# Banks, places and pairs in the mixed stage: a third PSUM bank for the routed rows, one and then two for the first head's items

## The chip, the cores and the metric

The kernel runs on one core of a Trainium2 chip. Its time is the device time of one launch, in microseconds (us); lower is better.

## The reference

One token block `x` of 2048 x 128 is normalised, and the output is `x + s * g`:

```python
xn = layernorm(x)
q, k, v = heads(xn @ w_qkv.T)                       # 16 heads of 64
q = q * cos + rotate_half(q) * sin + fenc           # k likewise
s = softmax(q @ k.T * 64 ** -0.5) @ v @ w_out.T + b_out
p = softmax(xn @ router_w + router_b)               # 64 experts, the best 8, renormalised
routed = sum_e cw_e * (silu(xn @ w1_e + b1_e) @ w2_e + b2_e)     # hidden size 32 each
shared = sum_i silu(xn @ sw1_i + sb1_i) @ sw2_i + sb2_i          # two of hidden size 256
g = silu(routed + shared)
```

## The kernel before

The work has three stages. In the first (to about 56 us) the tokens are normalised and turned, the router is evaluated and the shared experts are computed. The second, from 56 to about 183 us, computes the 64 routed experts. The third is attention: 16 heads in 8 pairs, a steady loop that takes the rest of the time.

**The routed stage.** The 64 experts of hidden size 32 form 16 slices of 128 hidden units; the tokens form 4 chunks of 512. A slice of a chunk is called a row here: 64 rows, and the text numbers the last 48 of them by their block B, 0 to 47, and the 16 before them -16 to -1. One row passes through five steps. TensorE's `up` (three matmuls, high and low halves) writes a PSUM bank; ScalarE's `silu_routed` works in that bank; VectorE's `weigh` multiplies it with the routing weight into `hid`; ScalarE's `high_weighed` makes the high half; GpSimd's `low_hidden` the low half; TensorE's `down`, four rows later, adds it into `ps_y`. Buffers of `hid` and its halves are four deep. Two banks, `ps_h[:, n % 2, 0, :]`, hold the `up` results, so `up` of row n waits (`hid_ready`) for `weigh` of row n-2. ScalarE's order is `silu(n+1)`, then `high(n)`.

**The mixed blocks.** In blocks 0 to 47 the kernel also prepares the first head with `items`: four projections `proj` (q and k of 512 tokens, three matmuls), four `v` items, and `max` items (score tiles of which VectorE takes the row maximum). Hand-written tables say which block holds which: `PROJ_BLOCK`, `V_BLOCK`, `MAX_BLOCK`. TensorE runs `up`, the item, then `down` in each block; VectorE `weigh`, then the item's part (`aux`). Items use the two banks `ps_h[:, k % 2, 1, :]`; item k waits for the release (`aux_free`) of item k-2's bank; from item `RING` on they use three banks of `ps_a`, which is the space of `ps_y`.

**After a projection.** VectorE writes `turn1` and `turn2` (lines 1033 and 1035); SP moves `turn2` to `swapped` with four transfers; four blocks after the projection VectorE's `rope_add` makes two sums (1055, 1057); ScalarE's `high_part` follows in the sixth block, and GpSimd's `low_part` (1263) after `low_hidden` of the seventh. SP then moves halves to `km` and `qm` (371, 374). The first `max` item, in block 22, needs chunks 0 and 1; the 13th, in block 36, needs chunk 3. SP's queue is in the order swap 0, load of `w_in`, swaps 1 and 2, `move_keys(0)`, swap 3, `move_keys(1)`, `move_keys(2)`, `move_rest`. Single tasks hang on blocks too: `chunk_scale` in blocks 0 to 3, `split_cw` in 5 and 9, `turn_gate` and `keep_gate` in blocks 6 and 7, 22 and 23, 38 and 39; and in block -5 TensorE waits for `bound_diag`.

Of the kernel before, what the change touches and what calls it, by code (L numbers as in the profile page):

```python
# [111 lines left out]
MIXED = 3 * NBR  # L112
PROJ_BLOCK = (4, 11, 18, 25)
V_BLOCK = (7, 14, 21, 28)
MAX_BLOCK = 22
TURN_BLOCK = 43
# [54 lines left out]
def program(nc, x, w_head, wqkv_all, wf, bf, four, cos, sin, w_out, b_out, rw, rb, w1, b1, w2, b2, sb2,  # L171
            eye, out):
    ctx = ExitStack()
    with ctx:
# [153 lines left out]

        def aux_bank(k):

            return ps_h[:, k % 2, 1, :] if k < RING else ps_a[:, k % 3, :]

        def aux_before(k):

            if k < RING:
                return max(k - 1, 0)
            return k - 2 if k >= RING + 3 else 0

# [109 lines left out]
        def _(pe):  # L448
# [7 lines left out]
            def aux(it, k, g, hn, wo_count, turned):  # L456


                kind = it[0]
                dst = aux_bank(k)  # L460
                if k == RING:
                    pe.wait_ge(gate_done, 3)
                if aux_before(k) > 0:
                    pe.wait_ge(aux_free, on_dve(aux_before(k)))
                    if ORDER[aux_before(k) - 1][0] == "turn_o":
                        pe.wait_ge(ot_copied, TURNED[aux_before(k)])
                if kind == "max":
# [73 lines left out]
            def up(tc, j, n):  # L541

                if n >= 2:
                    pe.wait_ge(sil_ready, min(n - 1, SHARED))
                if n >= SHARED + 2:
                    pe.wait_ge(hid_ready, n - SHARED - 1)
                c = slice(j * P, (j + 1) * P)
                tok = bass.ts(tc, 512)
                mm3(ps_h[:, n % 2, 0, :], w1_hi[:, c], w1_lo[:, c], x_hi[:, tok], x_lo[:, tok]).then_inc(h_ready, 1)

# [52 lines left out]
            for j in range(NBR):  # L603
                up(0, j, SHARED + j)
                if j < DOWN:
                    down(NQ - 1, NB - DOWN + j, SHARED - DOWN + j)
                else:
                    if j == DOWN:
                        down_b2(0)
                    down(0, j - DOWN, SHARED + j - DOWN)  # L610
                if j == 8:
                    pe.wait_ge(bound_ready, 1)
                    nc.tensor.transpose(ps_h[0:5, 0, 1, 0:P], bound[:, 0:5], eye_sb[:]).then_inc(bound_turned, 1)
# [129 lines left out]
        def _(act):  # L743
# [101 lines left out]
            for c in range(NQ):  # L845
                for j in range(NBR):
                    n = c * NBR + SHARED + j
                    silu_routed(j, n)
                    if n > SHARED:
                        high_weighed(n - 1)  # L850
                    if c > 0 and j == 4:
                        silu_gate(c - 1)
                    B = (c - 1) * NBR + j
                    if B - 6 in PROJ_BLOCK:
                        high_part(PROJ_BLOCK.index(B - 6), 0, True)
                    if B == V_BLOCK[-1] + 6:
                        high_weights(1)
# [67 lines left out]
        def _(dve):  # L925
# [213 lines left out]
            for B in range(MIXED):  # L1139
# [86 lines left out]
        def _(pool):  # L1226
# [176 lines left out]
```

## Time and profile before

| | us |
|---|---|
| median of 3 runs | 1377.32 (1375.56 to 1377.73) |
| the profiled execution | 1377.63 |
| its span, first to last instruction | 1375.8 |
| routed stage in it, TensorE from block -16 to the last `down` | about 58.9 to 183 |

The span is the profile's clock for all rows below: times in a row are us from its start. Idle time in brackets behind a row is that of the engine just before the instruction, with what ended it. A matmul's length is its whole passage, so two that follow each other overlap; their starts tell the rate.

### The profile page before, as it was taken

What the parts mean: (1) busy time and instruction counts of PE and PEld (TensorE: products, weight loads), DVE (VectorE), ACT (ScalarE), POOL (GpSimd) and SP (SyncE); (2) the same over time, 40 slices, a digit from 0 to 9 for tenths busy, and PEclk for the clock granted to TensorE, in tenths of its full rate; (3) what the DMA queues carried; (4) which work ended last, traced back from release to release, by engine and by line L of the source; (5) the groups of instructions that cost most, each with busy time, mean ns of one, the idle gap of its engine ahead of it and who ended that gap; (6) DMA issues with size and microseconds to landing.
All of it is one profiled execution on the core that took longest, in us unless ns stands there. A gap on an engine that the chain in (4) does not pass through costs nothing.

```text
span 1375.8 us, 41839 instructions
## 1 busy us (share of the span) xinstructions
PE 1319.1 (96%) x17363; PEld 864.1 (63%) x17363; DVE 1190.7 (87%) x2139; ACT 1201.8 (87%) x1916; POOL 1154.7 (84%) x1191
## 2 busy tenths in 40 slices
PE   6988999999999999999999999999999999999997
PEld 3766655666666666666666666666656666666665
DVE  6786788898989898988999898989898899989883
ACT  5865688998999989998999899998999899989997
POOL 5866779897989889888989798988988898979866
PEclk8999999999999999999999999999999999999999
DMA  5101102020212112020202020211112020203101
GB/s 192 40 11 31 39 17 68 14 70 7 53 27 52 32 35 51 24 59 17 69 17 66 10 63 15 53 31 47 39 30 53 18 68 18 66 10 73 33 2 32
DMA packets 38876, 56.82 MB, mean 41 GB/s; under 512 B 9184, under 2 KB 20864, under 8 KB 38016
## 3 DMA queue, kind: packets, MB, share of 16 engines
q1 hardware_dynamic: 38688, 54.16, 15.7%
q8 instruction: 137, 2.24, 0.7%
q14 instruction: 51, 0.42, 0.1%
HBM read 11.01 MB, written 1.05 MB: 9 GB/s over the span
## 4 chain that ended last, share of the span: by engine, by line
PE 57%; POOL 14%; ACT 13%; DVE 9%; issue 5%; DMA 1%; SPq 0%; POOLq 0%; ACTq 0%; DVEq 0%
PE ps_s L660 10%; PE ps_s L661 10%; PE ps_a L475 10%; POOL pl L1291 8%; PE ps_o L688 5%; PE ps_o L687 5%; PE ps_o L685 5%; ACT ph L865 5%; ACT pf L873 3%; DVE max_p L1022 3%; ACT ps_s L876 3%; POOL turn L1271 2%; POOL swapped L1269 2%; PE ps_a L498 2%; POOL qk_lo L1263 1%
## 5 line engine op out<-in xcount | busy, mean ns | idle before, releaser
L1291 POOL TENSOR_TENSOR pl<-pf,ph 128x512 f16<-128x512 f32 x640 | 731.3, 1160 | 136.8 <-ACT pf L873 132.7
L1022 DVE TENSOR_REDUCE max_p<-ps_a 128x1 f32<-128x512 f32 x1007 | 677.2, 682 | 94.0 <-PE ps_a L475 81.6
L865 ACT ACTIVATE ph<-ps_s 128x1024 f16<-128x1024 f32 x512 | 530.3, 1036 | 88.9 <-PE ps_s L661 84.3
L685 PE MATMUL ps_o<-v,ph 128*128 128x65 f16 x4096 | 447.2, 192 | 1.2 <-POOL pl L1291 1.0
L687 PE MATMUL ps_o<-v,ph 128*128 128x64 f16 x4096 | 447.8, 193 | 0.0
L688 PE MATMUL ps_o<-v,pl 128*128 128x65 f16 x4096 | 446.3, 192 | 0.0
L685 PEld LDWEIGHTS ps_o<-v,ph 128*128 128x128 f16 x4096 | 380.2, 96 | 66.8 <-POOL pl L1291 1.8
L687 PEld LDWEIGHTS ps_o<-v,ph 128*128 128x128 f16 x4096 | 376.1, 96 | 68.8
L660 PE MATMUL ps_s<-qm,km 128*128 128x512 f16 x1024 | 387.4, 378 | 11.0 <-DVE pl L1159 9.8
L661 PE MATMUL ps_s<-qm,km 66*128 66x512 f16 x1024 | 389.3, 380 | 0.0
L475 PE MATMUL ps_a<-km,qm 128*128 128x512 f16 x1007 | 382.1, 379 | 0.0
L688 PEld LDWEIGHTS ps_o<-v,pl 128*128 128x128 f16 x4096 | 377.3, 98 | 0.0
L873 ACT ACTIVATE pf<-ps_s 128x512 f32<-128x512 f32 x640 | 374.5, 611 | 0.0
L1159 DVE TENSOR_TENSOR pl<-ps_s,ph 128x512 f16<-128x512 f32 x384 | 261.4, 681 | 20.1 <-ACT ps_s L876 17.0
L876 ACT ACTIVATE ps_s<-ps_s 128x512 f32<-128x512 f32 x384 | 239.7, 624 | 0.0
L475 PEld LDWEIGHTS ps_a<-km,qm 128*128 128x128 f16 x1007 | 98.9, 98 | 132.1 <-DVE max_p L1022 16.8
L660 PEld LDWEIGHTS ps_s<-qm,km 128*128 128x128 f16 x1024 | 99.3, 97 | 89.6 <-DVE pl L1159 35.1
L1253 POOL TENSOR_TENSOR hid_lo<-hid,hid_hi 128x512 fp32r<-128x512 f32 x80 | 107.4, 1355 | 37.1 <-ACT hid_hi L836 35.3
L661 PEld LDWEIGHTS ps_s<-qm,km 66*128 66x128 f16 x1024 | 98.8, 96 | 53.9
L1271 POOL TENSOR_TENSOR turn<-turn,swapped 128x512 f32<-128x512 f32 x60 | 76.1, 1268 | 4.7
L1269 POOL TENSOR_TENSOR swapped<-swapped,fenc 128x512 f32<-128x512 f32 x60 | 76.3, 1271 | 0.4 <-DMA swapped<-turn 0.2
L1263 POOL TENSOR_TENSOR qk_lo<-turn,qk_hi 128x512 f16<-128x512 f32 x64 | 74.2, 1159 | 2.0 <-ACT qk_hi L791 2.0
(191 smaller groups left out, 1406.9 us busy)
## 6 DMA issues: line engine op xcount, KB each, us to landing
swapped<-turn SPq DMA_DIRECT2D x256, 64.0 KB, 2.1
km<-qk_hi SPq DMA_DIRECT2D x32, 128.0 KB, 2.4
qm<-qk_hi SPq DMA_DIRECT2D x32, 128.0 KB, 2.4
qm<-qk_lo SPq DMA_DIRECT2D x32, 128.0 KB, 2.4
km<-qk_hi SPq DMA_DIRECT2D x64, 64.0 KB, 2.0
qm<-qk_hi SPq DMA_DIRECT2D x16, 256.0 KB, 3.5
km<-qk_lo SPq DMA_DIRECT2D x16, 256.0 KB, 4.1
w_sb<-w SPq DMA_DIRECT2D x2, 1024.0 KB, 6.7
```

The lines of the kernel that those rows point to most:

```text
L475: last = mm(dst, qm1[a][:, q0:q0 + P], km1[a][:, kc * 512:(kc + 1) * 512], start=True, stop=True)
L660: mm(dst, km1[a][:, kt], qm1[a][:, q], start=True, stop=False)
L661: last = mm(dst, km2[a][0:DH + 2, kt], qm2[a][0:DH + 2, q], start=False, stop=True)
L685: mm(dst[:, 0:OW], ph[:, L % 4, c], v_sb[a][:, kt, 0:OW], start=(kt == 0 and qt == 0), stop=False, skip_group_check=True)
L687: mm(dst[:, 0:DH], ph[:, L % 4, c], v_sb[a][:, kt, VW - DH:VW], start=False, stop=False, skip_group_check=True)
L688: last = mm(dst[:, 0:OW], pl[:, L % 4, c], v_sb[a][:, kt, 0:OW], start=False, stop=(kt == NT - 1), skip_group_check=True)
L865: nc.scalar.activation(ph[:, L % 4, :].rearrange("p (i q) -> p i q", i=2), ps_s[:, L % 2, :, :], ACT.Exp, scale=SCALE)\
L873: nc.scalar.activation(pf[:, n % PF, :], ps_s[:, L % 2, i, :], ACT.Exp, scale=SCALE).then_inc(exp_pool, 1)
L876: nc.scalar.activation(ps_s[:, L % 2, 0, :], ps_s[:, L % 2, 0, :], ACT.Exp, scale=SCALE).then_inc(exp_dve, 1)
L1022: V.tensor_reduce(max_p[:, U % 2, qt, kc:kc + 1], src, AX.X, ALU.max).then_inc(aux_free, 1)
L1159: V.tensor_tensor(pl[:, L % 4, 0:QC], ps_s[:, L % 2, 0, :], ph[:, L % 4, 0:QC], ALU.subtract).then_inc(pl_dve, 1)
L1291: G.tensor_tensor(pl[:, L % 4, c], pf[:, n % PF, :], ph[:, L % 4, c], ALU.subtract).then_inc(pl_pool, 1)
```

## The change

Routed rows rotate over three banks, m % 3 of (`[1, 0]`, `[0, 0]`, `[0, 1]`), so `up` of row n waits for `weigh` of row n-3. The third is taken from the items: those before block `MAX_BLOCK` (seven: four projections, three `v`) all use the bank `[1, 1]`, each waiting for the item before it; those from there to `RING` alternate between `ps_a[:, 0, :]` and `[1, 1]`. Projections move from blocks 4, 11, 18, 25 to 2, 8, 14, 21, `v` items from 7, 14, 21, 28 to 4, 10, 17, 26, and the first `max` item from 22 to 23. The pair of rope sums is split: first sum in the fourth block after the projection, second in the fifth; `high_part` and `low_part` come in the seventh and eighth. The number of instructions that compute is the same.

```diff
-PROJ_BLOCK = (4, 11, 18, 25)
-V_BLOCK = (7, 14, 21, 28)
-MAX_BLOCK = 22
+PROJ_BLOCK = (2, 8, 14, 21)
+V_BLOCK = (4, 10, 17, 26)
+MAX_BLOCK = 23
...
+TWO = len([it for work in AT_BLOCK[:MAX_BLOCK] for it in work])
+def item_bank(k):
+    if k < TWO:
+        return 3
+    return (0, 3)[(k - TWO) % 2] if k < RING else k % 3
+LAST_OF = [0, 0, 0, 0]
+BEFORE = []
+for _k in range(len(ORDER)):
+    BEFORE.append(LAST_OF[item_bank(_k)])
+    LAST_OF[item_bank(_k)] = _k + 1
...
         def aux_bank(k):
-            return ps_h[:, k % 2, 1, :] if k < RING else ps_a[:, k % 3, :]
+            return ps_h[:, 1, 1, :] if item_bank(k) == 3 else ps_a[:, item_bank(k), :]
+        def routed_bank(m):
+            return (ps_h[:, 1, 0, :], ps_h[:, 0, 0, :], ps_h[:, 0, 1, :])[m % 3]
...
+                if k == TWO:
+                    pe.wait_ge(gate_done, 1)
-                if aux_before(k) > 0:
-                    pe.wait_ge(aux_free, on_dve(aux_before(k)))
+                if BEFORE[k] > 0:
+                    pe.wait_ge(aux_free, on_dve(BEFORE[k]))
...
             def up(tc, j, n):
-                if n >= 2:
-                    pe.wait_ge(sil_ready, min(n - 1, SHARED))
-                if n >= SHARED + 2:
-                    pe.wait_ge(hid_ready, n - SHARED - 1)
+                if n == SHARED:
+                    pe.wait_ge(sil_ready, SHARED)
+                elif 2 <= n < SHARED:
+                    pe.wait_ge(sil_ready, n - 1)
+                if n >= SHARED + 3:
+                    pe.wait_ge(hid_ready, n - SHARED - 2)
...
-                    if B - 6 in PROJ_BLOCK:
-                        high_part(PROJ_BLOCK.index(B - 6), 0, True)
+                    if B - 7 in PROJ_BLOCK:
+                        high_part(PROJ_BLOCK.index(B - 7), 0, True)
...
                 if B - 4 in PROJ_BLOCK:
-                    rope_add(PROJ_BLOCK.index(B - 4))
+                    rope_first(PROJ_BLOCK.index(B - 4))
+                if B - 5 in PROJ_BLOCK:
+                    rope_second(PROJ_BLOCK.index(B - 5))
...
-                if B - 7 in PROJ_BLOCK:
-                    low_part(PROJ_BLOCK.index(B - 7), 0)
+                if B - 8 in PROJ_BLOCK:
+                    low_part(PROJ_BLOCK.index(B - 8), 0)
```

Line numbers of the changed kernel are some 12 to 22 higher. VectorE from block 0's `weigh` on, before (`hid` is `weigh`, `fenc` is `chunk_scale`, `turn` the projection's part):

```order
L1065 TENSOR_TENSOR hid<-ps_h,cwx 128x512 [waits low_ready,sil_ready,ld_pos]
L1079 TENSOR_SCALAR fenc<-fenc,rope_scale 128x512
L1065 TENSOR_TENSOR hid<-ps_h,cwx 128x512 [waits low_ready,sil_ready]
L1079 TENSOR_SCALAR fenc<-fenc,rope_scale 128x512
L1065 TENSOR_TENSOR hid<-ps_h,cwx 128x512 [waits low_ready,sil_ready]
L1079 TENSOR_SCALAR fenc<-fenc,rope_scale 128x512
L1065 TENSOR_TENSOR hid<-ps_h,cwx 128x512 [waits low_ready,sil_ready]
L1079 TENSOR_SCALAR fenc<-fenc,rope_scale 128x512
L1065 TENSOR_TENSOR hid<-ps_h,cwx 128x512 [waits low_ready,sil_ready]
L1033 SCALAR_TENSOR_TENSOR turn<-ps_h,rope_scale,cos_sb 128x512 [waits aux_ready]
L1035 SCALAR_TENSOR_TENSOR turn<-ps_h,rope_scale,sin_sb 128x512
L1065 TENSOR_TENSOR hid<-ps_h,cwx 128x512 [waits low_ready,sil_ready]
```

And in the changed kernel, from the same instruction:

```order
L1085 TENSOR_TENSOR hid<-ps_h,cwx 128x512 [waits low_ready,sil_ready,ld_pos]
L1099 TENSOR_SCALAR fenc<-fenc,rope_scale 128x512
L1085 TENSOR_TENSOR hid<-ps_h,cwx 128x512 [waits low_ready,sil_ready]
L1099 TENSOR_SCALAR fenc<-fenc,rope_scale 128x512
L1085 TENSOR_TENSOR hid<-ps_h,cwx 128x512 [waits low_ready,sil_ready]
L1099 TENSOR_SCALAR fenc<-fenc,rope_scale 128x512
L1050 SCALAR_TENSOR_TENSOR turn<-ps_h,rope_scale,cos_sb 128x512 [waits aux_ready]
L1052 SCALAR_TENSOR_TENSOR turn<-ps_h,rope_scale,sin_sb 128x512
L1085 TENSOR_TENSOR hid<-ps_h,cwx 128x512 [waits low_ready,sil_ready]
L1099 TENSOR_SCALAR fenc<-fenc,rope_scale 128x512
L1085 TENSOR_TENSOR hid<-ps_h,cwx 128x512 [waits low_ready,sil_ready]
L1057 CAST v<-ps_h 128x4x64 [waits aux_ready]
```

The projection's two instructions moved from behind block 4's `weigh` to behind block 2's, and the `v` pair to behind block 4's.

TensorE in block 4 of the kernel before, `up`, then the item (a projection), which waits for the split weights alone:

```order
L452 MATMUL ps_h<-x_hi,w_hi 128x512 [waits hid_ready,sil_ready]
L453 MATMUL ps_h<-x_hi,w_lo 128x512
L454 MATMUL ps_h<-x_lo,w_hi 128x512
L452 MATMUL ps_h<-xh,w_hi 128x512 [waits w_split]
L453 MATMUL ps_h<-xh,w_lo 128x512
```

In the changed kernel block 4 holds `v`, twelve short matmuls of which five are shown:

```order
L464 MATMUL ps_h<-x_hi,w_hi 128x512 [waits hid_ready]
L465 MATMUL ps_h<-x_hi,w_lo 128x512
L466 MATMUL ps_h<-x_lo,w_hi 128x512
L464 MATMUL ps_h<-w_hi,xh 128x64 [waits aux_free]
L465 MATMUL ps_h<-w_hi,xl 128x64
L466 MATMUL ps_h<-w_lo,xh 128x64
L464 MATMUL ps_h<-w_hi,xh 128x64
L465 MATMUL ps_h<-w_hi,xl 128x64
```

The item now waits for `aux_free`, the release of the projection two blocks earlier; `up` waits for one `weigh` fewer.

GpSimd before, from the rows of the routed stage on (`hid_lo` is `low_hidden`, `qk_lo` is `low_part`; the 28 rows are the 16 ahead of block 0 and blocks 0 to 11):

```order
L1253 TENSOR_TENSOR hid_lo<-hid,hid_hi 128x512 [waits high_routed] x28
L1263 TENSOR_TENSOR qk_lo<-turn,qk_hi 128x512 [waits hi_done]
L1253 TENSOR_TENSOR hid_lo<-hid,hid_hi 128x512 [waits high_routed] x7
L1263 TENSOR_TENSOR qk_lo<-turn,qk_hi 128x512 [waits hi_done]
L1253 TENSOR_TENSOR hid_lo<-hid,hid_hi 128x512 [waits high_routed] x7
L1263 TENSOR_TENSOR qk_lo<-turn,qk_hi 128x512 [waits hi_done]
L1253 TENSOR_TENSOR hid_lo<-hid,hid_hi 128x512 [waits high_routed] x7
L1263 TENSOR_TENSOR qk_lo<-turn,qk_hi 128x512 [waits hi_done]
```

And in the changed kernel:

```order
L1275 TENSOR_TENSOR hid_lo<-hid,hid_hi 128x512 [waits high_routed] x27
L1285 TENSOR_TENSOR qk_lo<-turn,qk_hi 128x512 [waits hi_done]
L1275 TENSOR_TENSOR hid_lo<-hid,hid_hi 128x512 [waits high_routed] x6
L1285 TENSOR_TENSOR qk_lo<-turn,qk_hi 128x512 [waits hi_done]
L1275 TENSOR_TENSOR hid_lo<-hid,hid_hi 128x512 [waits high_routed] x6
L1285 TENSOR_TENSOR qk_lo<-turn,qk_hi 128x512 [waits hi_done]
L1275 TENSOR_TENSOR hid_lo<-hid,hid_hi 128x512 [waits high_routed] x7
L1285 TENSOR_TENSOR qk_lo<-turn,qk_hi 128x512 [waits hi_done]
```

The four `low_part` moved from behind blocks 11, 18, 25 and 32 to behind 10, 16, 22 and 29.

## Rows read from the trace of the kernel before

**Rows 1.** The page: busy time of each engine.
```profile
PE 1319.1 (96%) x17363; PEld 864.1 (63%) x17363; DVE 1190.7 (87%) x2139; ACT 1201.8 (87%) x1916; POOL 1154.7 (84%) x1191
```

**Rows 2.** Busy PE, PEld, DVE, ACT, POOL, 57 to 183 us; clock, DMA, GB/s.
```profile
57.00:183.00 126.00, 113.06 (x513) 81.16 (x511) 101.00 (x158) 83.28 (x138) 89.61 (x72) 0.96 0.09 22
```

**Rows 3.** TensorE in order of time: start, length, line, idle time before.
```profile
73.35 0.47 PE L452 MATMUL ps_h<-x_hi,w_hi 128*128 128x512 f32 x1 [1.92 <-DVE hid L1065]
...
84.15 0.47 PE L452 MATMUL ps_h<-x_hi,w_hi 128*128 128x512 f32 x1 [1.58 <-DVE hid L1065]
...
104.96 0.47 PE L452 MATMUL ps_h<-x_hi,w_hi 128*128 128x512 f32 x1 [2.10 <-DVE hid L1065]
...
118.79 0.47 PE L452 MATMUL ps_h<-x_hi,w_hi 128*128 128x512 f32 x1 [1.13 <-DVE hid L1065]
...
129.81 0.59 PE L475 MATMUL ps_h<-km,qm 128*128 128x512 f16 x1 [2.95 <-DMA qm<-qk_lo]
...
149.83 0.47 PE L452 MATMUL ps_h<-x_hi,w_hi 128*128 128x512 f32 x1 [1.44 <-DVE hid L1065]
...
158.80 0.38 PE L475 MATMUL ps_h<-km,qm 128*128 128x512 f16 x1 [1.54 <-DMA km<-qk_hi]
```

**Rows 4.** TensorE's busy time and mean granted clock in three stretches.
```profile
72.00:78.00 6.00, 4.65 (x14) 0.72 0.00 0
105.00:111.00 6.00, 6.00 (x19) 0.72 0.09 21
129.00:135.00 6.00, 5.19 (x21) 0.72 0.03 7
```

**Rows 5.** TensorE in order of time, steady blocks.
```profile
95.79 1.05 PE L566 MATMUL ps_y<-eye_sb,gate_t 128*128 128x128 f32 x8
...
97.38 0.20 PE L452 MATMUL ps_h<-w_hi,xh 128*128 128x64 f16 x1
...
97.74 0.48 PE L452 MATMUL ps_y<-hid_hi,w_hi 128*128 128x512 f32 x1
...
99.90 0.39 PE L452 MATMUL ps_h<-x_hi,w_hi 128*128 128x512 f32 x1
...
101.30 0.39 PE L452 MATMUL ps_h<-x_hi,w_hi 128*128 128x512 f32 x1
...
108.56 0.52 PE L452 MATMUL ps_h<-x_hi,w_hi 128*128 128x512 f32 x1
```

**Rows 6.** The same columns as rows 2, before and after block 12.
```profile
78.50:108.50 30.00, 26.12 (x118) 18.93 (x117) 28.37 (x51) 19.48 (x32) 21.57 (x16) 0.95 0.05 13
108.50:126.00 17.50, 16.37 (x90) 12.44 (x89) 11.19 (x17) 12.92 (x22) 14.07 (x12) 0.99 0.13 31
```

**Rows 7.** VectorE in order of time.
```profile
77.95 0.69 DVE L1065 TENSOR_TENSOR hid<-ps_h,cwx 128x512 f32<-128x512 f32 x1 [2.24 <-ACT ps_h L805]
...
86.19 0.42 DVE L1011 SCALAR_TENSOR_TENSOR w_lo<-w_in,wmax,w_hi 128x192 f16<-128x192 f32 x1
...
93.29 0.73 DVE L1033 SCALAR_TENSOR_TENSOR turn<-ps_h,rope_scale,cos_sb 128x512 f32<-128x512 f32 x1
93.95 0.73 DVE L1035 SCALAR_TENSOR_TENSOR turn<-ps_h,rope_scale,sin_sb 128x512 f32<-128x512 f32 x1
...
100.86 1.67 DVE L1055 TENSOR_TENSOR swapped<-swapped,fenc 128x512 f32<-128x512 f32 x1
102.57 1.64 DVE L1057 TENSOR_TENSOR turn<-turn,swapped 128x512 f32<-128x512 f32 x1
...
131.04 0.68 DVE L1055 TENSOR_TENSOR swapped<-swapped,fenc 128x512 f32<-128x512 f32 x1
```

**Rows 8.** VectorE's busy time in two stretches.
```profile
86.61:91.26 4.65, 4.60 (x7) 1.00 0.01 2
91.26:104.74 13.48, 13.10 (x19) 1.00 0.11 27
```

**Rows 9.** GpSimd: the second low part.
```profile
124.35 1.16 POOL L1263 TENSOR_TENSOR qk_lo<-turn,qk_hi 128x512 f16<-128x512 f32 x1
```

More of the change, by code:

```diff
@@ L329, in aux_bank @@
         def aux_bank(k):
-            return ps_h[:, k % 2, 1, :] if k < RING else ps_a[:, k % 3, :]
[L333 to L337, printed above, removed]
+            return ps_h[:, 1, 1, :] if item_bank(k) == 3 else ps_a[:, item_bank(k), :]
+        def routed_bank(m):
+            return (ps_h[:, 1, 0, :], ps_h[:, 0, 0, :], ps_h[:, 0, 1, :])[m % 3]
         block = ctx.enter_context(nc.Block())
@@ L460, in aux @@
                 dst = aux_bank(k)
+                if k == TWO:
+                    pe.wait_ge(gate_done, 1)
                 if k == RING:
                     pe.wait_ge(gate_done, 3)
-                if aux_before(k) > 0:
-                    pe.wait_ge(aux_free, on_dve(aux_before(k)))
-                    if ORDER[aux_before(k) - 1][0] == "turn_o":
-                        pe.wait_ge(ot_copied, TURNED[aux_before(k)])
+                if BEFORE[k] > 0:
+                    pe.wait_ge(aux_free, on_dve(BEFORE[k]))
+                    if ORDER[BEFORE[k] - 1][0] == "turn_o":
+                        pe.wait_ge(ot_copied, TURNED[BEFORE[k]])
                 if kind == "max":
@@ L541, in up @@
             def up(tc, j, n):
-                if n >= 2:
-                    pe.wait_ge(sil_ready, min(n - 1, SHARED))
-                if n >= SHARED + 2:
-                    pe.wait_ge(hid_ready, n - SHARED - 1)
+                if n == SHARED:
[4 more added lines that the diff above has]
+                    pe.wait_ge(hid_ready, n - SHARED - 2)
                 c = slice(j * P, (j + 1) * P)
                 tok = bass.ts(tc, 512)
-                mm3(ps_h[:, n % 2, 0, :], w1_hi[:, c], w1_lo[:, c], x_hi[:, tok], x_lo[:, tok]).then_inc(h_ready, 1)
+                bank = routed_bank(n - SHARED) if n >= SHARED else ps_h[:, n % 2, 0, :]
+                mm3(bank, w1_hi[:, c], w1_lo[:, c], x_hi[:, tok], x_lo[:, tok]).then_inc(h_ready, 1)
             def down(tc, j, n):
@@ L612, in _ @@
                     pe.wait_ge(bound_ready, 1)
-                    nc.tensor.transpose(ps_h[0:5, 0, 1, 0:P], bound[:, 0:5], eye_sb[:]).then_inc(bound_turned, 1)
+                    nc.tensor.transpose(ps_h[0:5, 1, 1, 0:P], bound[:, 0:5], eye_sb[:]).then_inc(bound_turned, 1)
                 if j == 11:
@@ L803, in silu_routed @@
                 act.wait_ge(h_ready, n + 1)
-                bank = ps_h[:, n % 2, 0, :]
+                bank = routed_bank(n - SHARED)
                 nc.scalar.activation(bank, bank, ACT.Silu, bias=b1_sb[:, j:j + 1]).then_inc(sil_ready, 1)
@@ L1049, in aux, with rope_first @@
                         V.tensor_tensor(s_acc[:, t, :], src, s_acc[:, t, :], ALU.add).then_inc(aux_free, 1)
-            def rope_add(c):
+            def rope_first(c):
                 dve.wait_ge(swap_done[c % 2], 4 * DMA * (c // 2 + 1))
@@ L1055, in rope_add, with rope_second @@
                 V.tensor_tensor(swapped[:, c % 2, :], swapped[:, c % 2, :], fenc[:, c * 512:(c + 1) * 512], ALU.add).then_inc(rope_a, 1)
+            def rope_second(c):
                 dve.wait_ge(rope_a, c + 1)
@@ L1064, in weigh @@
                 dve.wait_ge(low_ready, n - 3)
-                V.tensor_tensor(hid[:, j % 4, :], ps_h[:, n % 2, 0, :], cwx[:, t], ALU.mult).then_inc(hid_ready, 1)
+                V.tensor_tensor(hid[:, j % 4, :], routed_bank(n - SHARED), cwx[:, t], ALU.mult).then_inc(hid_ready, 1)
             def keep_gate(tc):
@@ L1094, in bound_diagonal @@
                 dve.wait_ge(bound_turned, 1)
-                link(V.tensor_reduce(bound[0:5, 5:6], ps_h[0:5, 0, 1, 0:P], AX.X, ALU.max))
+                link(V.tensor_reduce(bound[0:5, 5:6], ps_h[0:5, 1, 1, 0:P], AX.X, ALU.max))
                 V.tensor_scalar(diag[0:5, 0:5], eye_sb[0:5, 0:5], bound[0:5, 5:6], None, ALU.mult).then_inc(bound_diag, 1)
```

## The prediction

> **What bounds the kernel now.** The page first: TensorE is busy for 96% of the span [rows 1]. Most of the span is attention, which the change doesn't touch, so what it can win lies in the routed stage. There TensorE is busy for 113.06 of 126 us at a mean clock of 0.96 [rows 2]: 12.9 us idle, in a stage whose every row passes TensorE twice. Its instructions in order of time give the places [rows 3]: it waits for `weigh` 1.92 us in block -5, 1.58 in block 0, 2.10 in block 11, 1.13 in block 18, 1.44 in block 32, and for transfers to `qm` and `km` 2.95 in block 22 and 1.54 in block 36; together 12.66. After three of these seven, the 1.92, the 2.10 and the 2.95, the granted clock drops to the lower level, 1.2 GHz; each of three stretches of 6 us around them has a mean of 0.72 [rows 4], so each loses 0.28 x 6 = 1.7 us. None of 1.58 and below was followed by such a fall. Floor of what is lost: 12.66 + 3 x 1.7 = 17.8 us.
>
> Who is late differs by place. From 78.5 to 108.5 us VectorE is busy for 28.37 of 30 us [rows 6]: there the stage goes at VectorE's pace, and a bank more moves TensorE's waits without shortening VectorE's work. Elsewhere a single burst (the sums of `rope_add`) or a transfer is late, and there a bank or an earlier projection takes the wait away.
>
> A block without an item costs TensorE 1.40 us (99.90 to 101.30), a group of three matmuls 0.70; a projection is such a group, 0.65 to 0.70; a `v` item 0.36 (97.38 to 97.74); `turn_gate` about 0.8 (95.79 to the `up` that lies 0.79 ahead of 97.38) [rows 5].
>
> **The change, part by part.**
>
> *Block -5 (three banks).* `up` there waits for `weigh` of block -7 (two before) behind `split_cw`; with three banks it needs the row before that, which is done. TensorE runs on to the end of the block, about 1.4 us, and then meets the wait for `bound_diag`, which VectorE issues just after the same late `weigh`: by the start at 73.35, which is 0.2 after that `weigh`, it is ready at about 73.7. So 1.92 becomes about 1.2, and I take it that no fall follows, as none followed 1.13 to 1.58. The `weigh` that stands at 77.95 [rows 7] then comes when the order of ScalarE and VectorE allows it, about 75.7: gain 2.3. If the clock does fall, 0.6.
>
> *Block 0 to 12 (VectorE's pace, and one bank for the items).* I measure both kernels from the end of the split weights, 86.19 + 0.42 = 86.61 [rows 7], to `up` of block 12. Before: 108.56 [rows 5] less 86.61 = 21.95, with the wait of 2.10 and its fall in it. After: the first projection runs at once in block 2, but VectorE comes to it only behind two `chunk_scale` more. Two rows and a third with their scales take 4.65 us [rows 8] and the projection's two instructions 1.32 (two starts 0.66 apart, [rows 7]): the bank is free 6.0 us after the split. TensorE has less to do before it stands at `v` in block 4: the projection and four groups, 3.5. It waits about **2.4 us** there, where the kernel before waits for nothing. Then VectorE has, up to the end of the second projection, what it had from 91.26 to 104.74 without the last `weigh` (the same gate copy, `split_cw`, `v`, rope pair and one projection): 13.48 less 0.6 and some of 0.38 idle, 12.6. TensorE needs `v` 0.36, the two bias matmuls 0.47, `turn_gate` 0.8 and 13 groups, 10.7, before it stands at the second `v` in block 10: a second new wait of **1.9 us**. To `up` of block 12 it is `v`, a `down` and block 11, 2.5, and 0.2 for hand-overs. Sum 6.0 + 12.6 + 2.5 + 0.2 = 21.3: gain 0.7. But a wait of 2.4 us is longer than two that were followed by a fall, so I count one fall. It costs 1.7 on TensorE; VectorE has some rows in hand, so 1.1 of it reaches the path, and with TensorE later the second wait shrinks below 1.6, so that no second fall is counted. Net: -0.4.
>
> *Blocks 12 to 21.* VectorE has slack here, 11.19 busy of 17.5 us [rows 6]. The pair of sums behind the 1.13 is split and a third row is in hand: gain 1.1. Projections and `v` items change places, their number up to the end of the stage is the same.
>
> *Block 22 or 23 (transfers).* The second `low_part` ends at 124.35 + 1.16 = 125.51 [rows 9], and the first `max` starts at 129.81: 4.3 us for SP's four transfers and their landing. It now follows row 16 instead of 18, and the item is in block 23 instead of 22. GpSimd finishes a row when TensorE is about three blocks further on, so from there four blocks with a projection, bias matmuls and an `up` lie ahead, 7.4 us, against 1.16 + 4.3: some 2 us to spare. SP's queue isn't in the way: swap 2 comes from block 14, swap 3 from block 21, behind these four. Gain 2.95, and the fall after it, 1.7.
>
> *Blocks 25 to 36.* The last pair of sums: 1.44 before. Now VectorE has `max` and the first sum in block 25, `v` and the second in block 26, and two `max` items further on TensorE needs a bank that it is late with; I leave 1.1 of wait and take 0.3. The 1.54 in block 36: the fourth `low_part` comes three blocks earlier, at least 4.2 us. Gain 1.5.
>
> *Hidden.* `high_part` and `low_part` one block later after the projection: under GpSimd's and ScalarE's slack (89.61 and 83.28 busy of 126, [rows 2]); if a `low_part` fell where GpSimd is just in time, 1.2 each. `up` of block -16 now waits for the last shared row's silu: under 0.3. The wait for `gate_done` is long over in block 23. All transfers keep their number, sizes and order.
>
> Sum: 2.3 - 0.4 + 1.1 + 2.95 + 1.7 + 0.3 + 1.5 = 9.5, and 0.3 of small gaps ahead of `up` that three banks close: **9.8 us**. From the profiled 1377.63 that is 1367.8; the median of the runs lies 0.3 lower, so **1367.5**.
>
> **A rule to weigh.** The rope sums take 1.67 and 1.64 us at 100.86, but 0.68 at 131.04 [rows 7], while GpSimd stands still. The Trainium skill, SBUF — State Buffer, section "SBUF: two separate sides", says that a VectorE instruction with two SBUF inputs and a GpSimd one exclude each other for a whole instruction. The trace agrees. By that rule splitting a pair saves nothing, each half meets a GpSimd instruction of its own; at its worst the first pair costs 0.7 more and the sum would be 9.1 instead of 9.8. The sum above goes by the rows.
>
> **The rivals.**
> 1. *The front gives everything back.* The clock falls in block -5 too and after both new waits, so that blocks -16 to 12 gain nothing or lose 1 to 2 us; left are the transfers, their fall and the 1.1, 5.5 to 6: 1372. For it: VectorE's 28.37 of 30 us, two waits near 2 us. Against it: in block -5 only 1.2 us are idle. Chance 0.22.
> 2. *No fall anywhere.* All of 17.8 but the new waits (1.2 + 2.4 + 1.9 + 1.1, and 0.5 at the first items): gain 10.7 to 12: 1366 down to 1365. For it: which waits are followed by a fall rests on seven cases. Chance 0.15.
> 3. *The change doesn't do it:* SP or GpSimd is late by other work, the `max` waits for `km` stay, and the front is even. Then within 2.7 us. Against: seven us of lead. Chance 0.05.
> 4. *Slower: one bank for seven items.* Place: `v` and projections in blocks 4, 8, 10, 14, 17, 21 each wait for the item before. If each waited 2.4 us and the clock fell after each, that is 6 x 4.1 = 24.6 us, against 17.8 to win: 1384. It decides from the fifth such wait on. Against: behind block 12 VectorE is busy for 11.19 of 17.5 us [rows 6], and four to six blocks lie between most items. Chance 0.04.
>
> The forecast has 0.54. It alone lies between 1365.5 and 1370. To leave out no more than 2 in 10 the range takes rival 1's middle and rival 2: 1364.0 to 1372.3. A difference of 0.2% (2.7 us) is what a measurement of this kernel can tell. Faster 0.91, same 0.05, slower 0.04.
>
> **What the profile would show.** Right: in the changed trace no wait for DMA ahead of the first and 13th `max`; TensorE waits 2 to 2.5 us for a `turn` instruction at block 4's `v` and nearly as long in block 10; 57 us to the last `down` shorter by some 10 us; attention as long as before. The forecast is wrong if TensorE waits for `hid_lo` instead (GpSimd as the new bound), if two or more falls remain, or if attention's rate changes.

## The result, and the profile after

The changed kernel takes **1364.62 us** (median of 4 runs, 1363.42 to 1366.08) beside 1377.53 for the kernel before in the same comparison: a ratio of 0.9898, 95% interval 0.988 to 0.9915. That is 12.9 us faster by the medians, where 9.8 was forecast; on the 1377.32 that the forecast started from the ratio gives 1363.3, which lies 0.7 below the lower end of its range. The profiled run took 1364.24 us, its span 1362.5, 13.4 less than before.

TensorE's waits from 57 to 190 us in the changed kernel, grouped by what ended them (total, times, longest); the first group is two waits in the routed stage, to be set against the seven of [rows 3], and the second group lies in attention:

```profile
PE ps_h L464 <- DVE turn L1052: 3.6, 2, 2.2
PE ps_s L677 <- DVE pl L1181: 1.7, 2, 0.9
```

The seven waits of [rows 3] became two, both new. Their rows, and those of the first and 13th `max`, from TensorE's timeline (start, length, instruction, idle before it):

```profile
87.94 0.24 PE L464 MATMUL ps_h<-w_hi,xh 128*128 128x64 f16 x1 [2.22 <-DVE turn L1052]
101.81 0.20 PE L464 MATMUL ps_h<-w_hi,xh 128*128 128x64 f16 x1 [1.34 <-DVE turn L1052]
123.52 0.39 PE L489 MATMUL ps_a<-km,qm 128*128 128x512 f16 x1
145.07 0.39 PE L489 MATMUL ps_h<-km,qm 128*128 128x512 f16 x1
```

The `v` items of blocks 4 and 10 wait for the one bank, 2.22 and 1.34 us, where 2.4 and 1.9 were forecast. Both `max` items start with no wait: the transfers are in time. The clock, in stretches of 6 us of TensorE (start:end, length, busy, granted clock, DMA share, GB/s):

```profile
72.00:78.00 6.00, 6.00 (x27) 1.00 0.00 1
87.00:93.00 6.00, 5.05 (x26) 0.72 0.24 60
129.00:135.00 6.00, 6.00 (x26) 1.00 0.04 11
```

One fall to 1.2 GHz is left of the three in [rows 4], and it follows the wait of 2.22. The whole routed stage, as in [rows 2]:

```profile
57.00:171.00 114.00, 110.21 (x519) 80.82 (x519) 98.73 (x159) 84.66 (x141) 92.06 (x73) 0.99 0.10 25
```

Idle time of TensorE in the stage went from 12.9 us to 3.8.

**Where the time was won.** The 64 `weigh` instructions of VectorE are the stage's milestones. Four of them in the changed kernel (blocks 0, 12, 23, 47), and the same four before:

```profile
82.13 0.69 DVE L1085 TENSOR_TENSOR hid<-ps_h,cwx 128x512 f32<-128x512 f32 x1
105.94 0.69 DVE L1085 TENSOR_TENSOR hid<-ps_h,cwx 128x512 f32<-128x512 f32 x1 [0.37 <-ACT ps_h L822]
124.41 0.69 DVE L1085 TENSOR_TENSOR hid<-ps_h,cwx 128x512 f32<-128x512 f32 x1 [1.60 <-ACT ps_h L822]
165.79 0.69 DVE L1085 TENSOR_TENSOR hid<-ps_h,cwx 128x512 f32<-128x512 f32 x1
```

```profile
86.66 0.69 DVE L1065 TENSOR_TENSOR hid<-ps_h,cwx 128x512 f32<-128x512 f32 x1
110.27 0.69 DVE L1065 TENSOR_TENSOR hid<-ps_h,cwx 128x512 f32<-128x512 f32 x1 [1.34 <-ACT ps_h L805]
134.56 0.69 DVE L1065 TENSOR_TENSOR hid<-ps_h,cwx 128x512 f32<-128x512 f32 x1 [2.11 <-ACT ps_h L805]
179.47 0.69 DVE L1065 TENSOR_TENSOR hid<-ps_h,cwx 128x512 f32<-128x512 f32 x1
```

A start before less the start of the same row in another kernel is that kernel's lead: 4.53, 4.33, 10.15, 13.68 us here. This ledger, made so for every run below, places a gain by block, which the total can't. Its first column is block -16, the first row of the stage: a lead there was there before anything that the edits touch, apart from block -16's own wait, and differs between executions of one kernel (0 and 0.6 for the kernel before), so a gain ahead of block 0 is read as block 0 less block -16. "Falls" are stretches at the lower clock from 57 us to the last row, "attn" those in attention (the one at the very end, as the work runs out, is in every trace and is left out); "rest" is the span less the start of block 47's row, so attention.

| kernel | block -16 | 0 | 12 | 22 | 23 | 36 | 47 | falls | attn | rest |
|---|---|---|---|---|---|---|---|---|---|---|
| before | 0 | 0 | 0 | 0 | 0 | 0 | 0 | 3 | 0 | 1196.4 |
| changed | 0.1 | 4.5 | 4.3 | 5.5 | 10.2 | 12.0 | 13.7 | 1 | 0 | 1196.7 |
| after_again | 0.2 | 4.6 | 4.4 | 5.6 | 10.2 | 12.1 | 13.8 | 1 | 0 | 1197.2 |
| rows_two | 0.3 | 3.1 | 3.8 | 4.7 | 9.4 | 11.0 | 12.7 | 0 | 2 | 1200.1 |
| pair_whole | 0.2 | 4.6 | 6.0 | 6.3 | 11.7 | 12.1 | 13.7 | 0 | 1 | 1198.5 |
| pair_again | 0.1 | 4.5 | 4.4 | 4.6 | 10.1 | 10.4 | 12.1 | 1 | 0 | 1197.7 |
| old_tables | -0.5 | 4.0 | 6.9 | 8.7 | 6.9 | 8.6 | 7.0 | 1 | 2 | 1200.0 |
| tables_only | 0.7 | 0.7 | 1.0 | 0.1 | 5.2 | 5.8 | 7.5 | 1 | 2 | 1199.8 |
| waits_only | 0.2 | 3.0 | 3.9 | 4.0 | 3.9 | 4.0 | 4.0 | 1 | 2 | 1199.6 |
| waits_again | 0.1 | 3.0 | 3.2 | 3.3 | 3.0 | 3.1 | 3.1 | 2 | 0 | 1196.8 |
| first_rows_three | -0.2 | 4.2 | 3.6 | 3.7 | 3.5 | 3.6 | 3.6 | 2 | 0 | 1197.3 |
| before_again | 0.6 | 2.1 | 1.6 | 1.4 | 1.1 | 1.2 | 1.1 | 2 | 0 | 1196.9 |
| spread_items | 0.1 | 4.5 | 5.3 | 6.5 | 11.2 | 13.0 | 14.7 | 1 | 1 | 1198.8 |
| spread_second | 0.3 | 4.7 | 5.3 | 5.9 | 11.1 | 13.0 | 14.7 | 1 | 1 | 1198.8 |

### The profile page after: what moved, and what is told of

Read it like the earlier page. It is cut to its first block, busy times and chain, and to the rows that moved or that the text cites. A ratio compares the mean times of both kernels' runs of the same rounds, so it can differ in the third digit from the quotient of the medians.

```text
span 1362.5 us, 41777 instructions
## 1 busy us (share of the span) xinstructions
PE 1314.4 (96%) x17363; PEld 862.8 (63%) x17363; DVE 1187.0 (87%) x2139; ACT 1201.6 (88%) x1916; POOL 1156.2 (85%) x1191
## 4 chain that ended last, share of the span: by engine, by line
PE 56%; POOL 17%; ACT 12%; DVE 8%; issue 4%; DMA 1%; SPq 0%; POOLq 0%; ACTq 0%; DVEq 0%
POOL pl L1313 10%; PE ps_s L677 10%; PE ps_a L489 9%; PE ps_s L678 9%; PE ps_o L705 5%; PE ps_o L704 5%; PE ps_o L702 5%; ACT ph L882 5%; ACT pf L890 3%; ACT ps_s L893 2%; POOL turn L1293 2%; POOL swapped L1291 2%; DVE max_p L1039 2%; PE ps_a L512 2%; POOL qk_lo L1285 2%
```

## The experiments

The forecast's theory is its sum: transfers and their fall 6.15 us, front and middle 3.65. Two rivals to it: the number of falls differs from run to run and carries part of the difference; or the excess over 9.8 sits in pieces that the sum sized too small, before block 0 and at the rope pair. "Ledger" below is the table above.

### The banks and the tables taken apart

rows_two: the changed kernel with the routed rows on two banks again.

```diff
-            return (ps_h[:, 1, 0, :], ps_h[:, 0, 0, :], ps_h[:, 0, 1, :])[m % 3]
+            return (ps_h[:, 0, 0, :], ps_h[:, 1, 0, :])[m % 2]
...
-                if n >= SHARED + 3:
-                    pe.wait_ge(hid_ready, n - SHARED - 2)
+                if n >= SHARED + 2:
+                    pe.wait_ge(hid_ready, n - SHARED - 1)
```

> The changed kernel with the routed rows on two banks again (the third is left unused), tables, single item bank and split sums kept. Theory A (the third bank gave what came before block 0, 4.5 us by the weigh starts, and the waits behind the rope sums): about 6 us slower than the changed kernel, 1371; in its trace the wait of about 2 us in block -5 with its fall of the clock is back, and TensorE waits for weigh behind each rope sum. Rival B (the third bank only moves waits, the gain is the tables'): within 2 us of the changed kernel, 1366.

old_tables: the changed kernel with the three tables of before. tables_only: the kernel before with the three tables of the change. The diff of the second; the first is its reverse:

```diff
-PROJ_BLOCK = (4, 11, 18, 25)
-V_BLOCK = (7, 14, 21, 28)
-MAX_BLOCK = 22
+PROJ_BLOCK = (2, 8, 14, 21)
+V_BLOCK = (4, 10, 17, 26)
+MAX_BLOCK = 23
```

> The changed kernel with the three tables of before (projections 4, 11, 18, 25; v 7, 14, 21, 28; max from 22); banks and split sums kept, so low_part comes in the eighth block. Theory A: TensorE reaches the first max sooner and the transfer lands a block later than in the kernel before, so it waits 4 to 6 us there with a fall of the clock, and about 3 in block 36: 8 us slower than the changed kernel, 1372.6; the waits at blocks 4 and 10 are gone from there, but a wait for the release of the projection comes at block 7 or not at all. Rival B (banks give little): slower than 1375.

> The kernel before with the three new tables only: two banks for rows, two for items, sums in one block, low_part in the seventh. Theory A: it gains the transfer waits, their fall and nothing ahead of block 0, 6 us against the kernel before, 1371.4; the waits for weigh in blocks -5, 0 and behind the rope sums stay. Rival B: 10 us or more, 1367.

Measured: rows_two 1368.15 us, ratio 0.9925 (0.9912 to 0.9937); old_tables 1374.88, 0.9977 (0.9967 to 0.9986); tables_only 1372.49, 0.9955 (0.9942 to 0.9969). In old_tables the first `max` waits again, and longer than before:

```profile
122.71 0.58 PE L489 MATMUL ps_a<-km,qm 128*128 128x512 f16 x1 [4.53 <-DMA qm<-qk_lo]
```

So theory A held for it (4 to 6 us of wait with a fall). Everything ahead of this `max` came 8.7 us sooner and the transfers did not keep up, since their `low_part` comes a block later after the projection; the wait is 1.6 us longer than the 2.95 of [rows 3], the clock fell behind it as it did before, and of the lead of 8.7 us 6.9 were left a block later. A second wait for a transfer, 3.16 us, follows at the 13th, and no fall comes with it. So banks without places feed a wait:

```profile
151.84 0.38 PE L489 MATMUL ps_a<-km,qm 128*128 128x512 f16 x1 [3.16 <-DMA km<-qk_hi]
```

```profile
150.00:156.00 6.00, 4.16 (x19) 1.00 0.65 157
```

tables_only is the reverse: both transfer waits are gone (its step from block 22 to 23 is 5.1 us), but the waits at the two row banks stay, eight of 8.5 us in all where the kernel before has six of 8.4:

```profile
PE ps_h L452 <- DVE hid L1065: 8.5, 8, 1.9
```

Tables alone win 0.45%, all but the tables 0.23%, both together 1.0% and 0.9% in the changed kernel's two comparisons: more than the sum. Some of that excess is not the routed stage's: in the ledger the two leads at block 47, 7.5 and 7.0, make 14.5 beside 13.7, and both traces have two falls in attention that the changed kernel's have not. In rows_two the group of waits at the row banks is smaller:

```profile
PE ps_h L464 <- DVE hid L1085: 3.5, 5, 1.5
PE ps_s L677 <- DVE pl L1181: 1.7, 2, 0.9
PE ps_h L464 <- DVE turn L1052: 0.8, 1, 0.8
```

Theory A wanted 1371 for rows_two and rival B 1366; the result lies between, and the fall that A expected in block -5 was not there. The third bank is worth 2.1 to 3.7 us by the ratios (0.9925 against 0.991 and 0.9898, the changed kernel's two, with intervals that overlap), 1.0 by the traces at block 47, where rows_two had no fall and the changed kernel one; 1.0 + 1.7 for that fall, as pair_whole and pair_again below differ by it, is 2.7.

### The rope pair

pair_whole: the changed kernel with both sums in one block, as before.

```diff
                     rope_first(PROJ_BLOCK.index(B - 4))
-                if B - 5 in PROJ_BLOCK:
-                    rope_second(PROJ_BLOCK.index(B - 5))
+                    rope_second(PROJ_BLOCK.index(B - 4))
```

> The changed kernel with both rope sums in the fourth block after the projection; high_part and low_part stay in the seventh and eighth. Theory A (with a third bank the burst is covered, the split matters little): 0 to 1 us slower, 1365. Rival C (the split removed the waits of 1.13 and 1.44 and the 1.1 that were expected at block 29): about 3 us slower, 1367.6, with TensorE waiting for weigh in blocks 9 to 10, 15 to 16 and 28 to 30.

Measured 1366.76 us, 0.9917 (0.9904 to 0.993), with 13.7 at block 47 as in the changed kernel: no difference, it seemed. But its clock had not fallen after the same wait in block 4:

```profile
87.92 0.20 PE L464 MATMUL ps_h<-w_hi,xh 128*128 128x64 f16 x1 [2.22 <-DVE turn L1052]
```

```profile
87.00:93.00 6.00, 5.08 (x36) 1.00 0.24 60
```

So the same kernel was run once more, pair_again:

> The changed kernel with whole pairs of sums, profiled once more. In its first trace no fall followed the wait of 2.22 us in block 4, and one stood at 1327 us. Theory K: falls in other places; with a fall in block 4 it is about 12 us ahead at block 47 instead of 13.7, which would show that its sums in one block cost 1.7 us against the changed kernel. Rival L: the same as before.

This time the clock fell there, and the lead at block 47 is 12.1. With equal falls the changed kernel is 1.6 us ahead; the ratios (0.9917 beside 0.9898 and 0.991) have intervals that overlap and don't show it by themselves. The place is clear whatever the falls: from block 23 to 36 both traces with whole pairs gain 0.4 us, and both of the changed kernel 1.9. The clock of pair_again, then VectorE at its last pair, then TensorE behind it:

```profile
87.00:93.00 6.00, 5.02 (x25) 0.72 0.24 60
```

```profile
128.95 1.60 DVE L1072 TENSOR_TENSOR swapped<-swapped,fenc 128x512 f32<-128x512 f32 x1
130.58 1.67 DVE L1077 TENSOR_TENSOR turn<-turn,swapped 128x512 f32<-128x512 f32 x1
132.17 0.68 DVE L1085 TENSOR_TENSOR hid<-ps_h,cwx 128x512 f32<-128x512 f32 x1
```

```profile
133.70 0.39 PE L489 MATMUL ps_h<-km,qm 128*128 128x512 f16 x1 [1.60 <-DVE v L1059]
```

and VectorE at the same place in the changed kernel:

```profile
128.86 1.61 DVE L1072 TENSOR_TENSOR swapped<-swapped,fenc 128x512 f32<-128x512 f32 x1
130.40 0.68 DVE L1085 TENSOR_TENSOR hid<-ps_h,cwx 128x512 f32<-128x512 f32 x1
131.00 0.41 DVE L1057 CAST v<-ps_h 128x256 f16<-128x256 f32 x1
131.44 0.42 DVE L1059 TENSOR_TENSOR v<-ps_h,v 128x256 f16<-128x256 f32 x1
131.78 0.68 DVE L1077 TENSOR_TENSOR turn<-turn,swapped 128x512 f32<-128x512 f32 x1
```

The split moves one sum behind `v`, so that the `max` item has its bank in time. The second sum takes 0.68 instead of 1.67: it began 0.03 us ahead of a GpSimd subtraction, which took 1.80 where the one after it took 1.29. That is a matter of the place and not of the split as such. The eight sums of the four pairs took 9.4 us in the changed kernel and 10.1 in pair_again: the last pair was 1.0 shorter when split, the third 0.6 longer.

### The stage before block 0

waits_only: the kernel before, where `up` of routed rows no longer waits for `sil_ready`.

```diff
-                if n >= 2:
-                    pe.wait_ge(sil_ready, min(n - 1, SHARED))
+                if n == SHARED:
+                    pe.wait_ge(sil_ready, SHARED)
+                elif 2 <= n < SHARED:
+                    pe.wait_ge(sil_ready, n - 1)
```

> The kernel before with one edit: up of a routed row no longer waits for sil_ready beside hid_ready, and block -16's waits for the last shared row. Two banks, old tables, whole pairs. Theory P (ahead of block 0 most of the gain is timing: VectorE's cast of split_cw no longer meets a GpSimd instruction, 0.42 instead of 1.55 us, the wait in block -5 falls to about 1.5 and no fall of the clock follows): ahead by 2.5 to 3 us at block 0 and at the end. Rival A (that gain is the third bank's): 0.3 us or nothing, the cast takes 1.55 and the fall is there.

first_rows_three: waits_only with three banks for the rows of blocks -16 to -1 alone.

```diff
+        def routed_bank(m):
+            if m < NBR:
+                return (ps_h[:, 1, 0, :], ps_h[:, 0, 0, :], ps_h[:, 0, 1, :])[m % 3]
+            return ps_h[:, m % 2, 0, :]
...
+                if 3 <= m < NBR:
+                    pe.wait_ge(hid_ready, m - 2)
+                elif m >= NBR:
+                    pe.wait_ge(hid_ready, LASTROW[m])
```

> The same, and the third bank for rows of blocks -16 to -1 alone (no item needs it there); from block 0 on as before. Theory P: 1.4 us more than the kernel without the bank at block 0, 4.5 in all. Rival A: 4.5 against nothing. From block 11 on both share the waits of the kernel before, so at the end 3 to 5 us faster than before.

after_again: the changed kernel, unaltered.

> The changed kernel once more, on this chip, beside the kernel before: a control for the ledger of weigh starts. If what the first trace of it showed repeats, it is 13.7 us ahead at block 47 and about 0.990 of the kernel before; the wait of 2.22 in block 4 repeats, its fall of the clock may not (the kernel with whole pairs had the same wait and no fall).

Measured: waits_only 1376.31 us, 0.9992 (0.998 to 1.0004); first_rows_three 1375.18, 0.9979 (0.9969 to 0.999); after_again 1365.46, 0.991 (0.9896 to 0.9924), with its fall and its waits where the first trace had them. From block -16 to block 0 the ledger gains 2.9 us in waits_only, waits_again and rows_two, and 4.4 in first_rows_three and both traces of the changed kernel: the wait edit came with 2.9 us, and three banks for these rows add 1.5. Theory P held at block 0 and not at the end of the run, and the wait in block -5 fell to 0.64, not to about 1.5. From block -14 on the wait that was dropped is one that `hid_ready` already implies, so the edit takes away no waiting there, only the handling of a semaphore. One reason for the 2.9 is the cast of `split_cw` ahead of block -7's row. VectorE before:

```profile
69.12 1.55 DVE L1002 CAST cw<-cwx 128x512 fp32r<-128x512 f32 x1
70.71 1.77 DVE L1004 TENSOR_TENSOR cw<-cwx,cw 64x512 fp32r<-64x512 f32 x1
```

in waits_only:

```profile
68.88 0.42 DVE L1004 CAST cw<-cwx 128x512 fp32r<-128x512 f32 x1
69.33 1.67 DVE L1006 TENSOR_TENSOR cw<-cwx,cw 64x512 fp32r<-64x512 f32 x1
```

and in the changed kernel, with GpSimd beside it:

```profile
68.35 0.42 DVE L1019 CAST cw<-cwx 128x512 fp32r<-128x512 f32 x1
68.81 1.67 DVE L1021 TENSOR_TENSOR cw<-cwx,cw 64x512 fp32r<-64x512 f32 x1
```

```profile
67.04 1.31 POOL L1275 TENSOR_TENSOR hid_lo<-hid,hid_hi 128x512 fp32r<-128x512 f32 x1
68.58 1.34 POOL L1275 TENSOR_TENSOR hid_lo<-hid,hid_hi 128x512 fp32r<-128x512 f32 x1 [0.23 <-ACT hid_hi L853]
```

Before, GpSimd ran three of its subtractions without a pause here (66.31 to 70.40), and the cast took 1.55 us; in the changed kernel GpSimd's row ended as the cast began, and the cast took 0.42. It took 1.55 to 1.56 in the three traces with the old wait (before, before_again, tables_only) and 0.41 to 0.42 in the eleven others. In the six traces with two row banks there the cast and a GpSimd subtraction start within 0.02 us of each other; with the new wait the cast was short and the subtraction took 1.59 instead of 1.29, so it seems that the order had turned, by less than the starts on record can tell. In the changed kernel the next subtraction starts 0.23 us behind the cast. The next cast, in block 5, shows how little it takes: 0.41 us in before and 1.56 in before_again, the same code. The other reason is a fall. Two more runs, of the kernel before and of waits_only:

> The kernel before, profiled once more. Theory K (whether a wait of 1.5 to 3 us is followed by a fall of TensorE's clock isn't settled by its length, nor by the code, but changes from execution to execution): the weigh starts repeat up to the first fall, and the list of stretches under full clock differs somewhere from that of the first trace (block -5, block 11, block 22, none in attention). Rival L (the length settles it): the same three falls.

> The kernel with up's second wait removed, profiled once more: theory K expects other falls than in its first trace (one in block 22, one at 230 us and one at 1338 us in attention), each worth 1.2 to 1.7 us; rival L the same three. VectorE's cast of split_cw should again take 0.42 us, since what decides that is the order of two engines in the same stretch.

before_again took 1377.05 us (beside 1378.42), waits_again 1374.95. The kernel before, unaltered, is 2.1 us ahead of its own first trace at block 0. Of this 0.6 was there at block -16, and 1.5 opens where that one's clock fell in block -5. The same wait in before_again, 1.92 us as in [rows 3], and the clock behind it and in the stretch of the first transfer wait:

```profile
72.75 0.47 PE L452 MATMUL ps_h<-x_hi,w_hi 128*128 128x512 f32 x1 [1.92 <-DVE hid L1065]
```

```profile
72.00:78.00 6.00, 5.25 (x23) 1.00 0.01 3
...
129.00:135.00 6.00, 6.00 (x25) 0.72 0.00 0
```

### Places of the items between

Both new waits come from one bank for seven items, so two variants of the changed kernel give the items their second bank sooner. spread_items: `V_BLOCK = (6, 10, 17, 26)`, `TWO = 3`. spread_second:

```diff
-PROJ_BLOCK = (2, 8, 14, 21)
-V_BLOCK = (4, 10, 17, 26)
+PROJ_BLOCK = (2, 9, 14, 21)
+V_BLOCK = (5, 11, 17, 26)
...
-TWO = len([it for work in AT_BLOCK[:MAX_BLOCK] for it in work])
+TWO = 2
```

> The changed kernel with the first v item in block 6 instead of 4, and items alternating between two banks from the second v item on (block 10) instead of from block 23. If the two waits of 2.2 and 1.3 us for the release of a projection cost what they last, they and a possible fall go and the kernel is 2 to 4 us faster than the changed one, 1361. Rival V (VectorE sets the pace from block 0 to 12, the waits only show where TensorE stands): within 1 us of it.

> A version meant to be faster: the changed kernel with projections in 2, 9, 14, 21, v in 5, 11, 17, 26, and items alternating between two banks from the second projection on. The waits for a release (2.22 and 1.34 in the changed kernel, 2.1 for v's release in the one with v in block 6) should shrink to under 1 us each, so that no fall follows; 1 to 2.5 us faster than the changed kernel, 0.989 of the kernel before. If VectorE sets the pace there, no more than 1 us.

Measured 1364.38 us, 0.9904 (0.9889 to 0.9919), and 1365.41, 0.9905 (0.9892 to 0.9919). The wait in block 4 is gone from both, and a later one stands for it, of 2.09 and 1.43 us, each with a fall behind it. The 2 to 4 us of the first theory and the 1 to 2.5 us expected of spread_second did not come:

```profile
95.81 0.39 PE L464 MATMUL ps_h<-xh,w_hi 128*128 128x512 f16 x1 [2.09 <-DVE v L1059]
```

```profile
95.64 0.51 PE L464 MATMUL ps_h<-x_hi,w_hi 128*128 128x512 f32 x1 [1.43 <-DVE hid L1085]
```

In spread_items VectorE is busy for 20.89 of the 22 us from 82 to 104 us, so there was little left to win by moving items. Both lead by 1.0 us more at block 47, which neither ratio tells from the changed kernel. No run is clearly ahead of the changed kernel.

## Why the prediction was right in its places and too small in its sum

The forecast's terms against the ledger of the changed kernel:

| stretch | forecast | measured |
|---|---|---|
| up to block 0 (2.3, and 0.3 of small gaps) | 2.6 | 4.5 |
| block 0 to 12 | -0.4 | -0.2 |
| 12 to 22 | 1.1 | 1.2 |
| 22 to 23: transfer and its fall | 4.65 | 4.7 |
| 23 to 36: last pair | 0.3 | 1.9 |
| 36 to 47: transfer | 1.5 | 1.6 |
| sum | 9.8 | 13.7 |

The span holds slightly less (13.4), attention being 0.3 us longer in this trace; the medians hold 12.9.

**Right: the transfers.** The step of 4.7 us from block 22 to 23 and that of 1.6 behind block 36 are the two waits and one fall. tables_only has both steps (5.1 and 1.7) and rows_two too (4.7 and 1.7), so they belong to the tables, not to the bank. That the fall counted here goes for good is borne out as well: it followed the wait of 2.95 in all five traces that have it. old_tables shows what they'd cost otherwise.

**Right: one bank for seven items costs two waits, no more.** 2.22 and 1.34 against 2.4 and 1.9, one fall, net -0.2. That the net came so close has luck in it, since the fall is not certain: pair_whole, without it, gained 1.4 from block 0 to 12 in place of -0.2. Behind block 12 no item waited, as the 11.19 busy of 17.5 us [rows 6] had said. The rival that decides from five such waits on did not occur.

**Step that failed: "Block -5".** It took 1.92 to about 1.2 and dropped a fall, 2.3 us in all. The step sized the fall well and missed on two terms: the third bank, and the wait edit, which it had put at "under 0.3" the other way. Of the 4.5 us, 0.1 was there at block -16. (1) The fall that isn't there, about 1.5. It is in part chance: of the three traces with the wait of 1.92 two had it and before_again had not, while none of the eleven with 0.64 or no wait there had one. (2) The third bank, 1.5 (4.4 against 2.9, first_rows_three and waits_only; the same for the changed kernel and rows_two), where 0.7 was counted; the wait for `bound_diag` that was to take half of it did not come, no wait stands at this place in the changed trace. (3) The wait edit, 1.4: the cast at 0.42 instead of 1.55 is 1.1 of it, the rest small gaps. The Trainium skill, SBUF — State Buffer, section "SBUF: two separate sides", has a rule of this kind: of a VectorE instruction that uses both of its ports, or has two SBUF inputs, and a GpSimd one, whichever starts first holds the shared port pair for its whole instruction. The trace agrees as far as it goes, since the cast of 1.55 ended 0.27 us after GpSimd's third subtraction (70.67 and 70.40), and in waits_only the subtraction was the longer one; that this cast, with its single input, uses both ports no run here shows by itself. I weighed the rule for the rope pair and did not look for other VectorE instructions with a long and a short length.

**Step that failed: "Blocks 25 to 36".** "I leave 1.1 of wait and take 0.3": the wait did not come, and the stretch gave 1.9. Here I had held that splitting saves nothing on VectorE itself; at this pair the second half took 0.68 us and not 1.67, and lay behind `v`. pair_again, with the pair whole, has a wait of 1.60 there and 1.6 us less at the end, and the stretch gave it 0.4, about what was forecast for the split. The first pair is no evidence for the split: its sums took 0.68 and 0.87 in the changed kernel where [rows 7] has 1.67 and 1.64, but 0.68 and 0.69 undivided in pair_again, which is level with the changed kernel in block 12.

These two steps, 1.9 and 1.6 us, make 3.5 of the 3.9 by which the ledger exceeds 9.8.

**A rule of mine that fell:** that the length of a wait decides whether the clock falls. It had rested on seven waits of one trace. The wait of 2.2 us in block 4 was followed by a fall in the changed kernel, after_again and pair_again, and not in pair_whole, the same code as pair_again; the 1.92 in block -5 in the kernel before's first trace and not in before_again. In spread_second waits of 1.43 and 0.83 were followed by one, against my bound of 1.58, and in old_tables the 3.16 by none. The size of a fall was right: 1.5 us opens in block -5 (before, before_again), 1.6 in block 5 (pair_whole, pair_again) and 1.5 from block 11 to 12 between waits_only and waits_again. Those two are only 0.9 apart at block 47 because waits_again had come 0.8 ahead by its block-5 cast, 0.42 us instead of 1.55. The forecast let only 1.1 of a fall reach the path in block 4; it was 1.6. So chance in the falls has a part in each single comparison: some 1.5 us of the 13.4 between the two traces. The rival without any fall named a time (1366 down to 1365) close to the result, but not by its mechanism: a fall did occur, and what was won beyond the forecast came from the two steps above.

**How much is the clock's.** Every launch has its mean granted clock on record beside its time, to 0.001. Over the 50 launches of the kernel before that were made beside the experiments it runs from 0.989 to 0.996, and the time follows it (correlation -0.90). Within all kernels together, 120 launches, 0.001 less of the clock goes with 0.77 us more. An estimate from this, every kernel's mean time brought to the clock 0.995, with the 95% interval of the mean:

| kernel | launches | mean us | mean clock | at 0.995 |
|---|---|---|---|---|
| before | 50 | 1377.9 | 0.9930 | 1376.3 ± 0.2 |
| changed | 9 | 1365.0 | 0.9950 | 1365.0 ± 0.6 |
| rows_two | 4 | 1367.8 | 0.9942 | 1367.3 ± 0.9 |
| pair_whole, pair_again | 5 | 1366.8 | 0.9944 | 1366.3 ± 0.9 |
| tables_only | 6 | 1372.3 | 0.9938 | 1371.4 ± 0.8 |
| old_tables | 11 | 1374.6 | 0.9914 | 1371.8 ± 0.5 |
| waits_only, waits_again | 13 | 1376.5 | 0.9932 | 1375.1 ± 0.8 |
| first_rows_three | 12 | 1374.6 | 0.9937 | 1373.6 ± 0.5 |

Of the 12.9 us between the changed kernel and the one before, 11.3 are left at an equal clock; the other 1.6 come with fewer falls, some of which the change takes away itself (the one behind the transfer) and some of which are chance. The wait edit is worth 1.2 and three banks for the rows before block 0 another 1.5, which is what the ledger had (1.4 and 1.5). Tables alone are worth 4.9, all but the tables 4.5, both 11.3: 1.9 more than the sum, with about 1.1 either way.

**Open:** waits_only's own ratio can't be told from 1 (0.6 us slower to 2.8 faster); at an equal clock the edit is 1.2 us faster, with an interval of about 0.8 either way. Why old_tables has the lowest mean clock of all, 0.9914, these runs don't settle.

## What to carry to other kernels

A bank and an earlier place are one edit: with only the bank the lead ran into a transfer wait of 4.53 us, with only the places TensorE stood 8.5 us at the banks, as it had before. Look for VectorE instructions with two lengths in the same trace (0.42 and 1.55, 0.68 and 1.67) before costing a step that moves work on VectorE or GpSimd: a shift by a fraction of a microsecond can be worth 1 us each. And compare two traces row by row, with the falls of the clock counted, since one fall (1.5 to 1.6 us) was as large as the part under test. Where every launch has its mean clock on record, bring the kernels to an equal clock before comparing medians.

## What the runs showed of the hardware

A fall to the lower clock isn't fixed by the program. Besides block 4 above, a wait of 1.78 us in attention, the same in two runs of one kernel, was followed by a fall in one alone. Row and clock (start:end, length, busy, granted clock) of waits_only, then of waits_again:

```profile
229.96 0.22 PE L479 MATMUL ps_a<-eye,max_h 128*128 128x128 f16 x1 [1.78 <-POOL max_h L1282]
```

```profile
229.00:235.00 6.00, 5.04 (x43) 0.72 0.29 73
1337.00:1343.00 6.00, 6.00 (x75) 0.72 0.17 47
```

```profile
230.86 0.22 PE L479 MATMUL ps_a<-eye,max_h 128*128 128x128 f16 x1 [1.78 <-POOL max_h L1282]
```

```profile
229.00:235.00 6.00, 4.22 (x65) 1.00 0.39 90
1337.00:1343.00 6.00, 6.00 (x97) 1.00 0.17 47
```

Attention took 1199.6 us in the first and 1196.8 in the second, with the same instructions: two falls, 2.8 us. Across the fourteen traces, whose attention code is the same, it lies between 1196.4 and 1200.1, and the falls in it account for nearly all of that: 1196.4 to 1197.7 in the seven traces with none, 1198.5 to 1198.8 in the three with one, 1199.6 to 1200.1 in the four with two. The wait of 1.78 stands in all fourteen and was followed by a fall in four.
